# Moving a factor store and a rescaling step at three head-group rollovers

## The edit

In SyncE's order the factor store at a rollover moves from between the first and the second pair of the eight `SU` loads to behind the last one. In GpSimd's order `scaled(n + 1)` at a rollover moves from ahead of step k = 11 of the substitution to ahead of step k = 7, that is from behind 3 of its 14 steps to behind 7.

```diff
-            def blocks(n, new):
+            def blocks(n):
...
                 for a in range(4):
-                    if new and a == 1:
-                        key_factors((n + 1) // NG)
                     e.wait_ge(s_bo[a], 16 * n + 16)
...
-                blocks(n, new and n + 1 < NN)
+                blocks(n)
                 if n + 1 < NN and new:
+                    key_factors((n + 1) // NG)
                     spread(n + 1)
...
                 for k in range(14, 0, -1):
-                    if late and k == 11:
+                    if late and k == 7:
                         scaled(n + 1)
```

## What the kernel has to compute

```python
def step(S, inp):
    q_t, k_t, v_t, a_t, b_t = inp
    kS = jnp.einsum('bhd,bhdv->bhv', k_t, S)
    kkS = jnp.einsum('bhd,bhv->bhdv', k_t, kS)
    S = a_t[..., None, None] * (S - b_t[..., None, None] * kkS) + jnp.einsum('bhd,bhv->bhdv', k_t, v_t)
    o_t = jnp.einsum('bhdv,bhd->bhv', S, q_t)
    return (S, o_t)
...
q = _l2_norm(q)
k = _l2_norm(k)
a_lin = (x @ Wa.T).astype(jnp.float32)
alpha = jnp.exp(-jnp.exp(A_log) * jax.nn.softplus(a_lin + dt_bias))
beta = 2.0 * jax.nn.sigmoid(x @ Wb.T)
o, _S = _gdn_recurrence(q, k, v, alpha, beta)
```

## The kernel as it stood

| what | value |
|---|---|
| time, median of 3 runs | 1268.16 us (1265.23 to 1273.62) |
| the profiled execution, its own time | 1273.62 us |
| its span | 1271.8 us |
| PE, PEld | 1110.1 us (87%), 798.1 us (63%) |
| DVE, ACT, POOL | 905.4 us (71%), 797.3 us (63%), 596.8 us (47%) |
| chain that ended last, by engine | PE 52%, DVE 20%, issue 12%, ACT 6%, POOL 5%, DMA 2% |
| DMA `fscr<-SM` (the factor store) | x4, 32.0 KB, 2.9 us to landing |
| DMA `SM<-fscr` (the factor load) | x64, 128.0 KB, 3.0 us to landing |

### Profiler output for the unedited kernel

The page is one execution under the profiler, slowest core; times in us unless marked ns, Lnnn a source line. Parts: engine busy times, 40 slices in busy tenths (PEclk is TensorE's granted clock), DMA queues, the critical chain, the costliest instruction groups (busy, mean ns, idle before and its releaser), DMA issues.

```text
span 1271.8 us, 36893 instructions
## 1 busy us (share of the span) xinstructions
PE 1110.1 (87%) x14528; PEld 798.1 (63%) x14528; DVE 905.4 (71%) x1818; ACT 797.3 (63%) x1467; POOL 596.8 (47%) x1213
## 2 busy tenths in 40 slices
PE   5768899999999999999989989986879878797991
PEld 1113576676676676677677677775545445697990
DVE  4865789998899998999976777884457566251232
ACT  3756888888988888998865767753334333232330
POOL 2434467767566667667646655654010004004304
PEclk9878999999999999999988999997689888898996
DMA  4012261222222222222213222412001103397982
GB/s 152 1 43 69 54 167 53 55 71 56 53 73 49 56 55 73 52 61 61 60 43 88 54 61 65 70 34 29 8 14 22 30 8 129 128 299 266 334 295 54
DMA packets 131661, 106.33 MB, mean 84 GB/s; under 512 B 60112, under 2 KB 119376, under 8 KB 131232
## 3 DMA queue, kind: packets, MB, share of 16 engines
q1 hardware_dynamic: 129440, 99.76, 27.9%
q0 software_dynamic: 2048, 4.20, 1.0%
HBM read 84.06 MB, written 15.73 MB: 78 GB/s over the span
## 4 chain that ended last, share of the span: by engine, by line
PE 52%; DVE 20%; issue 12%; ACT 6%; POOL 5%; DMA 2%; SPq 2%; POOLq 0%; DVEq 0%; ACTq 0%
PE bank L1052 6%; PE pair L732 5%; DVE vc L1499 4%; PE bank L1059 3%; PE pair L696 3%; DVE AM L1569 3%; DVE kc L1499 3%; PE bank L1006 3%; PE bank L879 2%; PE bank L834 2%; PE bank L784 2%; PE pair L664 2%; PE bank L826 2%; POOL xs L2007 2%; PE pair L850 2%
## 5 line engine op out<-in xcount | busy, mean ns | idle before, releaser
L1953 POOL TENSOR_TENSOR SU<-SU 128x14 f32<-128x14 f32 (+6 forms) x448 | 156.0, 348 | 34.9
L1957 POOL TENSOR_TENSOR SU<-SU 128x14 f32<-128x14 f32 (+6 forms) x448 | 154.7, 345 | 35.1
L1499 DVE SCALAR_TENSOR_TENSOR vc<-vy,conv,vc 128x512 f32<-128x512 f32 x192 | 151.4, 788 | 13.9 <-ACT vc L1194 13.5
L1499 DVE SCALAR_TENSOR_TENSOR kc<-ky,conv,kc 128x512 f32<-128x512 f32 x162 | 126.9, 809 | 10.8 <-ACT kc L1168 9.9
L2033 POOL TENSOR_TENSOR RR<-RR,nh 128x8 f32<-128x8 f32 x32 | 65.2, 2037 | 134.6 <-DVE RR L1641 134.5
L1839 DVE TENSOR_TENSOR vy<-bank,vc 128x512 f32<-128x512 f32 x46 | 31.8, 692 | 100.3 <-PE bank L1052 99.1
L732 PE MATMUL pair<-SM,KQ 64*128 64x128 f32 (+1 forms) x512 | 74.8, 369 | 17.7 <-DVE AM L1569 13.9
L1929 POOL TENSOR_TENSOR st<-st,nh 128x4 f32<-128x4 f32 x16 | 19.0, 1185 | 119.0 <-DVE st L1475 110.2
L696 PE MATMUL pair<-xnT,WQ 128*128 128x512 f32 x128 | 74.3, 663 | 0.2 <-DVE SM L1518 0.2
L664 PE MATMUL pair<-xnT,WQ 128*128 128x512 f32 x128 | 72.7, 653 | 1.5 <-ACT xnT L1156 0.8
L1802 DVE TENSOR_REDUCE SM<-pair 128x4 f32<-128x1024 f32 x32 | 39.1, 1221 | 40.0 <-PE pair L964 39.0
(11 more groups left out here) (315 smaller groups left out, 3196.4 us busy)
## 6 DMA issues: line engine op xcount, KB each, us to landing
AM<-in_wex_dram SPq DMA_DIRECT2D x32, 768.0 KB, 5.7
SM<-dscr SPq DMA_DIRECT2D x58, 256.0 KB, 3.7
V<-in_wex_dram SPq DMA_DIRECT2D x14, 768.0 KB, 5.3
et<-dscr SPq DMA_DIRECT2D x38, 256.0 KB, 3.6
SM<-fscr SPq DMA_DIRECT2D x64, 128.0 KB, 3.0
scratch<-AM SPq DMA_DIRECT2D x128, 48.0 KB, 1.8
SU<-scratch SPq DMA_DIRECT2D x256, 15.5 KB
xs<-idle SPq DMA_DIRECT2D x2, 1472.0 KB, 9.4
```

The source lines that it names most:

```text
L1499: e.scalar_tensor_tensor(c, y[:, :, k:k + 256], conv[:, ct, k:k + 1], c, ALU.mult, ALU.add).then_inc(s_c, 1)
L1953: e.tensor_tensor(tmp[:, 0:k, 0:15 - k], sub[:, 0:k, k:k + 1].to_broadcast([128, k, 15 - k]), sub[:, k:k + 1, k + 1:16].to_broadcast([128, ...
L1957: e.tensor_tensor(sub[:, 0:k, k + 1:16], sub[:, 0:k, k + 1:16], tmp[:, 0:k, 0:15 - k], ALU.subtract).then_inc(s_su, 1)
```

## Timing with the edit

The edit cost 0.51% of the run time.

The changed kernel took 1275.26 us (median of 20 runs, 1266.56 to 1282.15), the kernel before 1268.22 us (20 runs, 1264.28 to 1273.62). The ratio is 1.0051, with a 95% interval of 1.0034 to 1.0069: slower by 0.5%, about 6.5 us (0.0051 x 1268.22). The profiled execution of the changed kernel took 1279.42 us, its span is 1277.6 us; that of before was 1271.8 us.

What follows compares the result with a forecast made beforehand. TensorE was taken to bound the kernel at three rollovers. Terms of 2.35 us at the first, 2.35 us at the second and 0.5 us at the third summed to 5.2 us (0.4%); forecast 1273.0 us, range 1267 to 1279 us.

Steps and rivals of the forecast that it cites:

- The wait at the first two rollovers: Gram product of the new group on TensorE: waits 2.35 us for the rescaling, at first and second rollover each.
- The wait is paid in full: Loop of Gram, AM, Gram on TensorE: nothing is idle for long, so the delay of 2.35 us stays.
- The third rollover: Gram product there: held about 1.2 us, later wait takes it up, 0 to 1.2 us remain, 0.5 us summed.
- The later wait as a cushion: TensorE at the third rollover: a matmul's 1.18 us wait for the substitution's end takes up the product's 1.2 us wait.
- the earlier substitution: GpSimd behind the SU loads: with the factor store out of their way, the substitution starts about 0.5 us earlier.
- The factors arrive in time: Factor loads at the first rollover: last one landed by about 285.8 us, ahead of the rescaling's start at 287.2 us.

## Afterwards

### Why the prediction was right, and where it missed

The forecast was 1273.0 us, 4.8 us over the median before, with 1267 to 1279 us as its range; its own sum of 5.2 us would give 1273.4 us. The kernel took 1275.26 us. The main cause of the slower time is the one it named: at the first two rollovers the rescaling on GpSimd ends after the place where TensorE would start the new group's Gram product, and TensorE stands idle for it, 2.10 and 1.76 us. With the rescaling moved alone the ratio to the kernel before was 1.0079 (1.0044 to 1.0114), with the store moved alone 0.999 (0.9958 to 1.0021).

- **The wait at the first two rollovers.** It was put at 2.35 us each, from the rescaling's new end at 288.9 us and the product's old start at 286.55 us. It came to 2.10 and 1.76 us. Steps 11 to 8 of the substitution lie between the old and the new place; they were put at 4.1 us and took 4.5 us (281.93 to 286.45 us), but the rescaling itself took 1.26 us and not 1.72 us. The mechanism was right and the size near.
- **The wait is paid in full.** The forecast had no later idle time take it up. With nine filler matmuls of TensorE in the place of the wait, the slot grew by 1.9 us for a delay of about 2.0 us, and so it did in the kernel before with the same delay. This step held.
- **The clock was left out of the sum.** This is the term that was missing, at least in the traces. After the change the slots grew by 6.1 and 4.4 us, more than twice the waits, because TensorE's granted clock fell to 0.50 (1.2 GHz) behind them, for about 10 and 7 us. In a second profile of the same kernel they grew by 3.4 and 2.9 us. With the wait filled by matmuls the clock stayed at 1.00 and the slots grew by 1.9 us. It also stayed at 1.00 at both rollovers in the kernel before, with the store moved alone and with the rescaling moved by two steps only, none of which has a wait there over 0.82 us. Over the four slots of the two profiles the growth is (6.1 + 4.4 + 3.4 + 2.9) / 4 = 4.2 us, of which some 1.8 us is the wait itself. What this adds to the median is not settled: the change and a busy delay of the same length in the kernel before came out at 1.0053 (1.0021 to 1.0084) and 1.0045 (1.0014 to 1.0077).
- **The third rollover.** The forecast held the product by 1.2 us there. It wasn't held at all: the rescaling ended at 683.36 us, the product started at 683.59 us with no wait. The step that failed is the time given to GpSimd between the old and the new place. The forecast gave no working for the 1.2 us; with the first rollover's lengths, 4.1 us for the four substitution steps and 1.72 us for the rescaling, it comes out near that, at 670.02 - 0.48 + 4.1 + 1.72 - 674.04 = 1.3 us. GpSimd of the kernel before had the third rollover's own lengths, 674.19 - 671.25 = 2.9 us and 1.27 us, and with them the rescaling ends at 673.8 us, ahead of the product's start at 674.04 us:

```profile
670.02 1.27 POOL L1965 TENSOR_TENSOR SM<-KQ,SM 128x512 f32<-128x512 f32 x1
671.25 0.26 POOL L1953 TENSOR_TENSOR SU<-SU 128x44 f32<-128x44 f32 x1
...
674.19 0.29 POOL L1953 TENSOR_TENSOR SU<-SU 128x56 f32<-128x56 f32 x1
```

After the change the four steps took 2.8 us there (679.28 to 682.09 us). The same step, a 44-element multiply, took 0.79 us at the first and 0.26 us at the third:

```profile
679.28 0.26 POOL L1952 TENSOR_TENSOR SU<-SU 128x44 f32<-128x44 f32 x1
```

VectorE ran convolutions on two inputs in SBUF (`ky` and `kc`) at that place in the first rollover. In the third it was on a pass with one of its inputs in PSUM (`pair`) until 679.62 us and then idle until 680.72 us. The VectorE timeline of the kernel after, first and third:

```profile
281.85 1.41 DVE L1498 SCALAR_TENSOR_TENSOR kc<-ky,conv,kc 128x512 f32<-128x512 f32 x2
...
678.50 1.12 DVE L1652 SCALAR_TENSOR_TENSOR X<-pair,RR,X 128x128 f32<-128x128 f32 x4
680.72 0.69 DVE L1616 TENSOR_TENSOR PP<-bank,lmask 128x512 f32<-128x512 f32 x1 [1.10 <-PE bank L772]
```

That VectorE slows GpSimd here was read from these rows and not tested by a run. VectorE itself was slow beside the rescaling of the first rollover: its convolution at 286.68 us took 1.58 us, where the one at 287.59 us of the kernel before took 0.75 us. The Trainium skill says in "GPSIMD Engine Reference", section "Key points", that GpSimd shares its SBUF interfaces with VectorE and is in contention with VectorE instructions that have two SBUF inputs; the 0.79 and 0.26 us agree.

- **The later wait as a cushion, and the earlier substitution.** The forecast took the 1.18 us wait at the third rollover as one for the substitution's end, which the earlier SU loads would shorten. It stayed at 1.19 us. It isn't a wait for the substitution: VectorE comes to the transpose of its result only behind the AM products, as its timeline of the kernel before shows, while GpSimd had been done at 679.65 us. So the earlier SU loads were worth nothing there. They brought the substitution forward by about 0.4 us (its first instruction came 11.37 and 11.34 us behind the third Gram product of the slot ahead at the first and third rollover, 11.74 and 11.77 us in the kernel before), where 0.5 us was forecast.

```profile
681.83 1.29 DVE L1572 TENSOR_TENSOR AM<-pair,et 128x512 f32<-128x512 f32 x2 [0.31 <-PE pair L732]
683.03 1.06 DVE L1581 STREAM_TRANSPOSE PP<-SU 128x512 f32<-128x512 f32 x1
```

- **The factors arrive in time.** The last factor load was put at about 285.8 us, ahead of the rescaling at 287.2 us. GpSimd had no wait for them after the change. With the store moved alone, the rescaling in its old place ahead of step k = 11 waited 1.74 us for them, started at 284.48 us, and the Gram product still came on time. So they landed about 1.3 us sooner than forecast.

That the sum came near is in part luck. It had 4.7 us for two waits that came to 3.7 us on average over the two profiles of the change, and 0.5 us for a third rollover that cost nothing; it had nothing for the clock, which by the same two profiles added 2 x 4.2 - 3.7 = 4.7 us. The errors go opposite ways, and the range of 6 us to either side took up the rest.

### What to carry to other kernels

A step on an engine that looks half idle can be the one that releases the bottleneck: before moving it, read how much time lies between its end and its consumer's start, here 286.55 - 285.25 = 1.3 us at the first rollover and 674.04 - 671.29 = 2.8 us at the third, and move it by no more than that. Read it at each place where the step runs, as the same instructions can take other times there. A wait of 2 us on TensorE has to be priced with what may follow at half clock, and not only with its length. Before an idle time is counted as a cushion, follow the instruction that ends it back on its own engine; it may stand behind other work there, and not behind the step that is moved.

### What the runs showed of the hardware

Six idle waits of 1.74 to 2.19 us ahead of the Gram product lie in the profiles of the change, of its second execution and of the rescaling moved alone. Behind five of them the granted clock fell, for stretches of different length (slots longer by 2.9 to 6.1 us); behind one of 2.19 us it didn't (slot longer by 2.2 us). Behind a wait of 0.82 us, and behind four busy delays of about 2.0 us, it stayed at 1.00.

In all ten cases without such a wait at these two places (the kernel before, the store moved alone, the rescaling moved by two steps, the wait filled, and the busy delay) the clock stayed at 1.00. That a wait of about 2 us is what brings it down rests on this count and on the filled waits. It isn't the only occasion: the kernel before fell to 0.63 in the stretch from 690 to 696 us, with waits of 1.18 and 1.25 us ahead of it, and after the change, with 1.19 and 1.09 us at the same place, the clock stayed at 1.00. The runs don't show what decides between the two.

The times vary from run to run whatever the kernel: the changed kernel's 20 runs spread over 15.6 us and those of the kernel before beside it over 9.3 us, but in the two later sets the kernel before spread over 15.4 us (31 runs) and 16.8 us (23 runs). So the spread isn't shown to come from these two waits.
